# A pre-norm decoder block on eight cores: the stages ahead of the experts rebuilt

### What does this kernel compute?

```python
def block(x, ctx):
    # causal self-attention, 8 heads of 16
    n = layernorm(x)
    q, k, v = split_heads(n @ w_qkv)
    s = q @ k.T / 4 + head_scale[h] * outer(q[:, :3] @ dirs[h], k[:, :3] @ dirs[h])
    s = where(causal, s, -inf)
    x = x + join_heads(softmax(s) @ v) @ w_out
    # cross-attention, one head of 128, 1,601 keys
    q = layernorm(x) @ Wq + bq
    k, v = ctx @ Wk + bk, ctx @ Wv + bv
    x = x + softmax(q @ k.T) @ v
    # 8 experts and a shared one, all computed; the two best are weighted in
    n = layernorm(x)
    g = sigmoid(n @ gate_w + bias); w = top-2 of g, divided by their sum
    eo[e] = gelu(n @ up_w[e] + up_b[e]) @ down_w[e] + down_b[e]      # 128 -> 512 -> 128
    out = 0.1 * (shared(n) + sum_e w[e] * eo[e])
    return x + out / (max(abs(out), -1) + 1e-6)
```

### What was edited?

- x arrives as rows only. VectorE normalises it (`xn`), PE transposes it, and q, k and v are made of `xnT`; the multiplications of q, k and v by the transposed rstd are gone.
- PSUM is eight banks, one for each head's scores. The order of heads is 0, 2, 4, 6, 1, 3, 5, 7, so that successive score products use different groups of 32 rows. The values of a head are 32 columns wide, and the sums of the heads go to four groups of 32 output partitions.
- wout and Wv are centred by a product with a matrix `centre` on PE instead of by VectorE.
- Context values are no longer computed. The softmax weights multiply the context rows (`crows`, a new transfer of 426 KB) into `mixed`, 64 columns a tile, in two column groups, and `mixed` is multiplied by Wv once.
- Cross scores are negated, come in three steps of two halves of 64 rows each, and accumulate on a term of bq. VectorE adds the key bias and finds one running minimum over all keys; all exps start behind it and nothing is rescaled.
- x1 and x2 are accumulated in a bank of PSUM instead of by VectorE.
- The `busy` products are 48 at the start and 4 in the heads; before there were 10, 13, 2, 2 and 20.

```diff
-WARM_START = 10
-WARM_MASKED = 13
-WARM_SOFTMAX = 20
+FILL_LOAD = 48
+FILL_TURNS = 4
+ORDER = (0, 2, 4, 6, 1, 3, 5, 7)
+STEPS = [((0, 256, 0, 0), (256, 512, 0, 1)),
+         ((512, 768, 256, 2), (768, 1024, 256, 3)),
+         ((1024, 1408, 512, 4), (1408, NK, 512, 5))]
...
         # tensor engine: x, q, k, v
-            for t in range(2):
-                last = tr(turn[0][:, t * P:(t + 1) * P], mean_var[:, t, 0:1].to_broadcast([P, P]),
-                          ident[:])
+            for t in range(2):
+                pe.wait_ge(xn_ready, t + 1)
+                tr(bank(6 - t)[:, 0:P], xn[:, t, :], ident[:]).then_inc(xn_turned, 1)
...
         # heads
+            def sum_heads(ns, ready):
+                pe.wait_ge(probsT_ready[ready], 1)
+                for t in range(2):
+                    for n in ns:
+                        h = ORDER[n]
+                        rows = slice(2 * D * (h // 2), 2 * D * (h // 2 + 1))
+                        values = v[:, t, h // 2].rearrange("p b d -> p (b d)")[:, h % 2 * D:h % 2 * D + 2 * D]
+                        last = mm(heads_bank[rows, :], values, probsT[:, n, t * P:(t + 1) * P],
+                                  start=(h % 2 == 0 and t == 0), stop=(h % 2 == 1 and t == 1))
-            for g in range(PAIRS - 1):
-                score_pair(g)
-            busy(WARM_SOFTMAX)
-            turn_pair(0)
-            score_pair(PAIRS - 1)
...
         # cross scores
+            def step(s, query, first, signal=None):
+                for half, (lo, hi, at, b) in enumerate(STEPS[s]):
+                    rows = slice(half * KD, (half + 1) * KD)
+                    last = mm(bank(b)[:, 0:hi - lo], query[rows], cT[rows, at:at + hi - lo],
+                              start=first, stop=not first)
-                mm(run_scores(i), qx[:], cT[:, lo:hi], start=True, stop=True).then_inc(cscore_filled, 1)
+            for s in range(len(STEPS)):
+                step(s, qx, False, cscore_filled)
...
         # weights times context
-                    product = mm(bank, cprobsT[0:m, j, :], vx[0:m, j, :], start=(j == first),
-                                 stop=(j == last))
+                    m, rows = tile_rows(j), slice(j % 2 * KD, (j % 2 + 1) * KD)
+                    product = mm(dst[rows, :], crows[0:m, j, :], cprobsT[0:m, j, :],
+                                 start=(j in first), stop=(j in last))
...
+            pe.wait_ge(mixed_ready, 1)
+            mm(x2cT_bank, wv2[:, 1:V], mixed[:], start=False, stop=True).then_inc(x2cT_filled, 1)
+            mm(x1_bank, mixed[:], wv2[:], start=False, stop=True, skip_group_check=True).then_inc(x2_filled, 1)
...
         # vector engine: the minimum
-                last = d.tensor_reduce(run_nmax[:, i:i + 1], run_scores(i), X, ALU.max, negate=True)
+            def lowest(n, scores):
+                return d.tensor_scalar(scores, scores, minus_bk[:, 0:1], low[:, n - 1:n] if n else None,
+                                       ALU.add, ALU.min, accum_out=low[:, n:n + 1])
...
         # scalar engine: the exps, then the turned weights
+            act.wait_ge(low_ready, 1)
+            for n in range(2):
+                exp_keys(n, cprobs[:, n * T * 2:(n + 1) * T * 2].rearrange("p (a k) -> p a k", a=2),
+                         banks(2 * n, T), low[:, 3:4])
+            for n, (lo, hi, _, b) in enumerate(STEPS[2]):
+                exp_keys(2 + n, cprobs[:, lo:hi], bank(b)[:, 0:hi - lo], low[:, 3:4])
```

More of the change, by code:

```diff
@@ L26 @@
 T = 2 * P
-PAIRS = H // 2
+GROUPS = H // 2
 NK, KD = 1601, 64
@@ L31 @@
 BANK = 512
[L35 to L38, removed]
+V = 1 + C
+W = V + 1
+ORDER = (0, 2, 4, 6, 1, 3, 5, 7)
+STEPS = [((0, 256, 0, 0), (256, 512, 0, 1)),
+         ((512, 768, 256, 2), (768, 1024, 256, 3)),
+         ((1024, 1408, 512, 4), (1408, NK, 512, 5))]
+HALF = [[(lo, hi) for lo, hi, _, _ in parts] for parts in zip(*STEPS)]
+CT_COLS = max(sum(hi - lo for lo, hi in half) for half in HALF)
 E, I = 8, 512
@@ L85, in sem, with bank, banks @@
             return st.enter_context(nc.semaphore(name))
-        scores = ps("scores", 4 * BANK)
-        turn = [ps("turn0"), ps("turn1")]
-        prod, total = ps("prod"), ps("total")
+        even, odd = ps("even", 4 * BANK), ps("odd", 4 * BANK)
+        def bank(b):
+            return (even if b < 4 else odd)[:, b % 4 * BANK:(b % 4 + 1) * BANK]
+        def banks(b, cols):
+            two = (even if b < 4 else odd)[:, b % 4 * BANK:(b % 4 + 2) * BANK]
+            return two.rearrange("p (a k) -> p a k", a=2)[:, :, 0:cols]
         x_at, x_cols = columns(X_PACK)
@@ L214, in decoder_half @@
[L214 to L218, removed]
+        sum_filled, oT_ready = sem("sum_filled"), sem("oT_ready")
+        wout_filled, wout_ready = sem("wout_filled"), sem("wout_ready")
+        w2_filled, w2_ready = sem("w2_filled"), sem("w2_ready")
@@ new lines, in decoder_half @@
+        wv_filled, wv_ready = sem("wv_filled"), sem("wv_ready")
+        x1cT_filled, x1cT_ready, x1_filled = sem("x1cT_filled"), sem("x1cT_ready"), sem("x1_filled")
+        qx_filled, raw_ready, qx_ready, bk_ready = sem("qx_filled"), sem("raw_ready"), sem("qx_ready"), sem("bk_ready")
+        rstd_turned = sem("rstd_turned")
+        cscore_filled, low_ready = sem("cscore_filled"), sem("low_ready")
+        cprobs_ready, cprobs_turned = sem("cprobs_ready"), sem("cprobs_turned")
+        cprobsT_ready = [sem(f"cprobsT_ready{n}") for n in range(4)]
@@ L225, in decoder_half @@
         y_ready, y_stored = sem("y_ready"), sem("y_stored")
[L229 to L232 removed]
         def score(h):
[L236 to L240, removed]
+            return bank(h // 2 + 4 * (h % 2))[:, 0:T]
+        heads_bank = bank(5)[:, 0:P]
+        turn_bank = [bank(0), bank(2), bank(3), bank(4), bank(0)]
+        wout_bank, w2_bank = bank(1)[:, 0:W], bank(1)[:, 256:256 + P + 3]
+        rden_bank = bank(2)[:, 0:P]
+        x1cT_bank, x1_bank = bank(6)[:, 0:P], bank(7)[:, 0:W]
+        raw_bank, rstd_bank = bank(6)[:, 0:P + 1], bank(6)[:, 256:256 + P]
+        wv_bank, bv_bank = bank(6)[:, 0:W], bank(6)[0:1, 256:256 + W]
+        cturn_bank = [bank(0), bank(1), bank(2), bank(3)]
+        TURNS = [(0, 4), (4, 8), (8, 11), (11, KT)]
+        mixed_bank, crden_bank = bank(4)[:, 0:P], bank(6)[:, 0:P]
+        x2cT_bank = bank(0)[:, 0:P]
         def tile_rows(j):
             return P if j < KT - 1 else LAST
[L246 to L261, removed]
+        up_bank = [bank(1), bank(2), bank(3), bank(0)]
+        down_bank = [bank(4), bank(5), bank(6)]
+        rstd3_bank = bank(6)[:, 0:P]
+        gate_bank = bank(7)[:, 256:256 + E]
         block = st.enter_context(nc.Block())
@@ L333, in _, with fill @@
             tr = nc.tensor.transpose
-            def busy(n):
+            def fill(n, b):
                 for _ in range(n):
-                    mm(prod[:, 0:P], zeros[:], zeros[:], start=True, stop=True)
+                    mm(bank(b)[:, 0:P], zeros[:], zeros[:], start=True, stop=True)
             pe.wait_ge(zeros_ready, 1)
-            busy(WARM_START)
-            def mask(g, cols, values, first):
-                bank = scores[:, g * BANK:(g + 1) * BANK].rearrange("p (a k) -> p a k", a=2)
-                mm(bank[:, :, cols], identb[:], values.unsqueeze(1).to_broadcast(
-                   [P, 2, values.shape[1]]), start=first, stop=False)
+            fill(FILL_LOAD, 7)
@@ L348, in _, with mask @@
+            def mask(b):
+                mm(bank(b)[:, 0:T], identb[:], masks[:], start=True, stop=False)
             pe.wait_ge(causal_ready, 1)
-            for g in range(PAIRS):
-                mask(g, slice(0, P), causal[:], True)
-            busy(WARM_MASKED)
             pe.wait_ge(seen_ready, 1)
-            for g in range(SEEN_FIRST):
-                mask(g, slice(P, T), seen[:], False)
+            for b in range(4):
+                mask(b)
+            pe.wait_ge(geo_ready, 1)
@@ L380, in _ @@
+            mm(bank(6)[:, 0:P], qf("wq"), xnT[:, 0:P], start=True, stop=True).then_inc(q_filled, 1)
             pe.wait_ge(wkg_ready, 1)
-            for t in range(2):
-                if t == 1:
-                    pe.wait_ge(rstdT_ready, 1)
-                mm(k_bank[t], wkg[:], xcT[:, t * P:(t + 1) * P], start=True, stop=True).then_inc(k_filled, 1)
-            for t in range(2):
-                last = mm(turn[0][:, t * C:(t + 1) * C], xcT[:, t * P:(t + 1) * P], qf("wv"),
-                          start=True, stop=True)
@@ L389, in _ @@
-            last.then_inc(v_filled, 1)
-            for g in range(SEEN_FIRST, PAIRS):
-                mask(g, slice(P, T), seen[:], False)
-            def score_pair(g):
-                pe.wait_ge(k_ready, 2)
-                rows = slice(2 * D * g, 2 * D * (g + 1))
-                for j in range(2):
-                    pe.wait_ge(q_ready, j + 1)
-                    last = mm(score(2 * g + j), q[rows, j, :], k[rows, :], start=False, stop=(j == 1))
-                last.then_inc(score_filled, 1)
```

(168 more changed lines are left out.)

497 lines of the change are left out of this document (195 added, 302 removed).

### What does the profiler show before the change?

The page is one execution under the profiler, slowest core; times in us unless marked ns, Lnnn a source line. Parts: engine busy times, 40 slices in busy tenths (PEclk is TensorE's granted clock), DMA queues, the critical chain, the costliest instruction groups (busy, mean ns, idle before and its releaser), DMA issues.

```text
span 50.8 us, 1035 instructions; the slowest of 8 cores (49.9 to 51.0 us)
## 1 busy us (share of the span) xinstructions
PE 45.6 (90%) x368; PEld 41.2 (81%) x368; DVE 28.2 (56%) x95; ACT 26.2 (52%) x85; POOL 7.2 (14%) x19
## 2 busy tenths in 40 slices
PE   2999999999999999999999948999999999999500
PEld 2999987776999999964799918999999999999400
DVE  0937325495859934408996642606899445327440
ACT  0910054089652427664996930399956844862000
POOL 4702980000000003100000003092000000000000
PEclk9999999999999999999999999999999999999999
DMA  0496999999999999999400000000000000000001
GB/s 0 124 261 143 206 245 217 312 387 358 319 358 342 339 310 368 319 329 232 142 4 19 0 0 0 0 6 0 0 0 0 0 0 0 0 0 0 0 0 52
DMA packets 1668, 6.85 MB, mean 135 GB/s; under 512 B 320, under 2 KB 960, under 8 KB 1280
## 3 DMA queue, kind: packets, MB, share of 16 engines
q1 hardware_dynamic: 1520, 6.60, 43.4%
q10 hardware_dynamic: 144, 0.20, 1.2%
HBM read 6.73 MB, written 0.07 MB: 134 GB/s over the span
## 4 chain that ended last, share of the span: by engine, by line
PE 88%; DVE 6%; issue 1%; DVEq 0%
PE scores L536 16%; PE prod L338 8%; PE scores L419 7%; PE scores L480 5%; PE turn L551 5%; PE total L551 5%; PE prod L551 5%; PE scores L399 5%; PE scores L445 4%; PE scores L502 4%; PE scores L345 3%; PE turn L410 3%; PE total L502 2%; PE turn L490 2%; PE total L445 1%
## 5 line engine op out<-in xcount | busy, mean ns | idle before, releaser
L670 ACT ACTIVATE hid<-scores,ffn_in 128x128 f32<-128x128 f32 x32 | 8.9, 375 | 3.1 <-PE scores L536 3.1
L536 PE MATMUL scores<-x3T,expert_in 128*128 128x128 f32 x64 | 8.4, 276 | 0.0
L536 PEld LDWEIGHTS scores<-x3T,expert_in 128*128 128x128 f32 x64 | 7.7, 192 | 0.0
L338 PE MATMUL prod<-zeros 128*128 128x128 bf16 x47 | 5.0, 273 | 1.0 <-DVE zeros L684 1.0
L338 PEld LDWEIGHTS prod<-zeros 128*128 128x128 bf16 x47 | 4.2, 127 | 1.6 <-DVE zeros L684 1.0
L299 POOL TENSOR_TENSOR rstd<-var_eps,minus_half 128x1 f32<-128x1 f32 (+1 forms) x3 | 1.8, 605 | 24.2 <-ACT squares L579 22.1
L600 ACT ACTIVATE probs<-scores,nmax 128x256 f32<-128x256 f32 x8 | 3.7, 475 | 1.8 <-DVE nmax L721 1.8
L419 PE MATMUL scores<-probsT,v 128*128 128x128 f32 x32 | 4.2, 275 | 0.0
L419 PEld LDWEIGHTS scores<-probsT,v 128*128 128x128 f32 x32 | 3.9, 192 | 0.0
L721 DVE TENSOR_REDUCE nmax<-scores 128x2 f32<-128x512 f32 x4 | 2.6, 687 | 1.6 <-PE scores L399 1.6
L551 PE MATMUL total<-expert_in,hid 128*128 128x128 f32 x24 | 3.2, 275 | 0.0
(11 more groups left out here) (171 smaller groups left out, 84.1 us busy)
## 6 DMA issues: line engine op xcount, KB each, us to landing
expert_in<-expert_w SPq DMA_DIRECT2D x3, 1536.0 KB, 15.2
down_b_in<-down_b SPq DMA_DIRECT2D x1, 576.0 KB, 20.7
cT<-ctxT SPq DMA_DIRECT2D x1, 400.2 KB, 7.7
cross_in<-cross_pack SPq DMA_DIRECT2D x1, 384.0 KB, 6.4
key_in<-key_pack ACTq DMA_DIRECT2D x1, 192.5 KB, 3.0
qv_in<-qv_pack SPq DMA_DIRECT2D x1, 129.0 KB, 5.1
x_in<-x_pack SPq DMA_DIRECT2D x1, 128.5 KB, 2.8
xT_in<-xT SPq DMA_DIRECT2D x1, 128.0 KB, 3.0
```

The costliest lines, as they stand in the source:

```text
L338: mm(prod[:, 0:P], zeros[:], zeros[:], start=True, stop=True)
L536: last = mm(scores[:, at:at + P], up_in(e, i), x3T[:] if e else x3cT[:], start=True, stop=True)
L670: a.activation(hid[:, e % 4, i, :], scores[:, at:at + P] if e else pre[:, i, :], ACT.Gelu, bias=ff("up_b")[:, e * IT + i:e * IT + i + 1]). ...
```

### How long did it take before?

| | before |
|---|---|
| median of 3 runs | 53.04 us (52.75 to 53.65) |
| span of the profiled execution, all cores | 49.9 to 51.0 us; page: 50.8 us |
| granted TensorE clock, mean of a core | 0.989 to 1.000 |
| PE busy | 45.6 us (90%) |
| PE weight loads busy | 41.2 us (81%) |
| VectorE busy | 28.2 us (56%) |
| ScalarE busy | 26.2 us (52%) |
| GpSimd busy | 7.2 us (14%) |
| expert stage (first product to last) | 30.97 to 47.98 us |

### Did it help?

Run time went up by 15.1%.

| | before | after |
|---|---|---|
| median of 6 runs | 53.34 us (52.71 to 53.89) | 60.71 us (60.53 to 61.34) |
| ratio, 95% interval | | 1.151 (1.144 to 1.157) |
| spans of the profiled execution | 49.9 to 51.0 us | 53.1 to 58.7 us |
| PE busy, core of the page | 45.6 us | 50.1 us |
| VectorE busy, core of the page | 28.2 us | 24.4 us |

The ratio leaves out executions in which one die lay more than 1% behind the other at a lower clock, or that were more than 1.5% above the fastest of their kernel, so it is not the ratio of the two medians.

What follows compares the result with a forecast made beforehand. PE order and latency, not DMA, were taken to bound the front, with PE full from the experts on. 3.0 + 0.7 - 0.6 + 1.0 - 0.4 = 3.7 us gained gave 49.3 us, range 47.7 to 51.9.

Steps and rivals of the forecast that it cites:

- the full clock in the sum: Wait for the final minimum ahead of the cross exps: the summed 3.7 us gain included no loss from half clock.
- the strongest way to the other side: PE without fill-in products during the minimum gets half clock; turns, sums, first expert products double; 54.3 us, slower 0.06.
- serial column groups: Narrow sums: column groups run serially; together with half clock this gives back the whole gain, leaving 54.3 us.
- Heads: Self-attention heads: last exp ends at 13.4 us instead of 14.8, overlapping 32-column sums end near 15.2 us; 3.0 us gained.
- Query: Cross-attention query: key-value projections leave PE, the statistics chain through GpSimd sets the end; 0.7 us more gained.
- Scores and minimum: Cross scores about 1.4 us instead of 2.69, but one final minimum precedes the first exp; 0.6 us given back.
- Tail: Behind the cross exps: turns and 64-column sums replace vx sums and rescaling; 3.0 us where it was 4.0.
- Last normalisation: Second normalisation, with the 1.28 us table load now closer to the path: costs about 0.4 us.

Runs made afterwards that it cites:

- 2.54 us of idle time: Kernel before, all four cross exps behind the final maximum and two of the four maxima taken twice: 57.01 us, ratio 1.070.
- 1.68 us: Kernel before with one part of the change alone, all four cross exps waiting for the final maximum of all keys: 54.77 us, ratio 1.032.

### Why was the prediction wrong?

The forecast was 49.3 us, 3.7 us faster; measured were 60.71 us, 7.4 us slower. The main cause is the one final minimum ahead of all exps, by two effects: TensorE idles for 2.40 us behind the cross scores, and its granted clock falls from 2.4 to 1.2 GHz, in the profiled execution on every core, for 3.4 us on six and for 13.7 us on the two slowest; and all exps start late. With products that merely keep TensorE at work in that wait the kernel took 56.19 us instead of 60.71 us; with the exps taken early it took 54.83 us. So the clock is worth 4.5 us and the late start 1.4 us more. Both figures have in them a clock of 0.81 that one die, or two cores of it, show late in the expert stage of these two kernels. On the other die the slowest core has spans of 53.2 to 53.7 us and of 52.0 to 52.3 us, against 58.7 to 59.6 us in the changed kernel; by these, as an estimate, the clock is worth about 5 us and the late start 1.2 us.

The step that failed first is the full clock in the sum, across the wait for the final minimum. Half clock was in the forecast only as the strongest way to the other side, with 54.3 us and a chance of 0.06 for slower. That TensorE would wait for the minimum and be granted half its clock was right. The reason given, that it is no longer fed with fill-in products there, was not: the kernel before has none at this place either (its 20 unread products stand at the softmax of the heads). There the first exps start on a maximum of their own, and TensorE goes from the cross scores to the first transposition with no idle time. The size (5.0 us) came near by luck in part: it had serial column groups in it, and these were not serial: on core 3 of the changed kernel 16 instructions of the narrow sums took 0.67 us, where 8 of full width took 1.06 us in the kernel before. And the 54.3 us had in them a gain of 3.7 us that did not come.

```profile
14.92 0.67 PE L379 MATMUL odd<-probsT,v 128*32 128x128 f32 x16
```

The wait was in plain sight: four pieces of 572 ns or more, one after another, with all exps behind them. The Trainium skill, "TensorE: Matmul & The Clock Gate", section "What's actually happening", states that the array's default is half rate, that activity releases it and idleness brings it back. The traces agree in the fall: 1.00 through the wait where 0.84 us (filled) or 1.27 us (early exps) of idle time were left, and 0.50 behind 2.40 us. The release is less plain: two cores stayed at 0.50 for 13.7 us in which TensorE was busy nearly all the time.

The larger miss is the sum for a full clock. From the first head exp to the second expert's first product the kernel before takes 21.8 us; the changed one, its clock held by filling products, takes 24.1 us. It is 2.3 us longer where 3.7 us less were forecast. From the second expert's first product to the last one it is 15.4 us in both at full clock, so the experts are untouched, as forecast. Step by step (the rows are of core 3 of the changed kernel):

- *Heads, 3.0 us forecast.* The stretch from the first exp to the last sum fell from 7.71 to 6.25 us, and the first exp came 0.2 us earlier, which is no more than kernels with the same front differ by (9.84 to 10.14 us): 1.7 us. The direction was right, both parts were put too high. By medians of the cores the last exp ended 0.8 us earlier, where 1.4 us were put, and the stretch from there to the last sum became 0.9 us shorter, where 1.6 us were put, since two transposed pieces, their copies and the reciprocal follow one another before the last sums.
- *Query, 0.7 us gain forecast.* It lost 0.7 us (3.69 to 4.43 us). The transposition of rstd, ready at 17.91 us, is issued behind the products of the query-bias term and runs at 19.24 us only. That no values are computed there any more did not help, since others had taken their place. This is read from the rows; no run took these products away.

```profile
17.36 0.55 POOL L267 TENSOR_TENSOR rstd<-var_eps,minus_half 128x1 f32<-128x1 f32 x1 [11.71 <-ACT squares L540]
...
18.50 0.81 PE L421 MATMUL odd<-cT,w2n 64*128 64x384 f32 x4
...
19.24 0.32 PE L437 MATMUL odd<-ident,rstd 128*128 128x128 f32 x1
```

- *Scores and minimum, 0.6 us loss forecast.* It lost 1.4 us: 2.1 us to the first exp (1.90 to 3.98 us), of which denser exps give back 0.7 us. What failed is the price of the minimum, taken from the plain maximum with 572 ns a piece: the new instruction also adds, writes and accumulates, takes 0.76 to 0.82 us for 512 keys and 0.14 us to read its result, and each waits for the one before, 3.09 us in all.
- *Tail, 1.0 us gain forecast.* It lost 1.05 us (4.00 to 5.05 us). Turns and narrow sums were priced, the products around them were not: three small ones stand ahead of the last sums, and leaving them out, with the exps taken early, gave 0.9 us back in the trace, and the time went from 54.83 to 53.84 us.
- *Last normalisation, 0.4 us loss forecast.* It was 0.58 us (1.35 to 1.93 us). The table load that the forecast put into it ends at 31.39 us on core 0, ahead of the last products of the cross-attention (31.47 us), so it cost nothing here.

Together 1.5 - 0.7 - 1.4 - 1.05 - 0.6 = -2.3 us. The steps ahead of the experts failed alike: each took the time of the work that goes away and left out what the new order puts in its place on an engine that works in order. What remains open: why two cores keep the half clock for 13.7 us and six for 3.4 us after the same idle time. No experiment told these apart. Nor does every execution lose the clock on every core: in four of the six, one or two cores of the changed kernel have a mean of 0.991 to 0.993 and spans of 52.3 to 52.7 us.

### What carries over to other kernels?

Before a reduction is gathered into one final value, look at what TensorE does until the value is there: the delay of the consumers is the small part of the bill, the clock after the idle time may be the large one, and with eight cores the unluckiest core sets the time. A few idle microseconds can be bridged with unread products or, better, by letting consumers start on a partial value. And list an in-order engine's whole queue between two marks, small products too, before its removed work is counted as time gained.

### What did the runs show of the hardware?

- The clock need not fall in the idle time: on core 3 of the changed kernel it fell at 24.6 us, within the wait, but on core 5 at 27.7 us, 1.5 us after PE had resumed. There it held at half for 13.7 us of nearly full PE work, 17 matmul instructions in 4 us against 39 at full clock.
- The same idle time does not always cost the clock: in the profiled executions it fell after 2.54 us of idle time on two cores of eight, after 1.68 us on none, after 2.40 us in the changed kernel on all; in other executions of the same kernels it was three to seven cores by their mean clock (2.54 us) and six to eight (2.40 us).
- A float32 product with 1 row of weights and 128 columns took 0.48 us for its two instructions, one with 128 rows 0.49 us.
- Sums of 32 output columns that go to four column groups overlapped: 16 instructions took 0.67 us, 8 with 128 output columns 1.06 us; both kinds pass 128 columns through.
- In the filled kernel all four cores of one die show 0.81 of the clock from about 43 us to the end, neither of the two usual levels, while the other die stays at 1.00. The Trainium skill, "TensorE: Matmul & The Clock Gate", section "Seeing it yourself", tells of a current limiter that takes a whole die to 13/16 of the clock once several of its cores run dense products; the rows of this kernel agree in the level and in that it is one die. With the early exps they do not: in the profiled execution only two of the four cores of the die go to 0.81, at 44 us, and the other two stay at 1.00.
